# Second factors of a feature-interaction kernel read back from a DRAM scratch instead of being selected by matmuls

## The diff under test

The features of a tile are kept in float32 and repeated three times along the partitions when they are turned, so that 117 partitions hold every feature as a first factor directly (`xa`). Each turned chunk is stored four times in succession to a DRAM scratch (`keep`), and the second factors of a step are 128 consecutive rows of it, at an offset that grows by three a step (`fetch`, one step each for the first two, later two steps in one transfer, one in the last). A step has 117 rows, and the last step of a chunk is a step like the others. There are direct steps in the first tile only; the third and fourth tiles look up ten small tables instead of six, and their one-hot work is spread over the first steps. Gathers are no longer tied to steps: a fill of 64 columns stands between every two of them. The diagonal copies are written in another order of dimensions, and turning the next tile starts at step 14 of 28 instead of 25.

```diff
-DIRECT = [[1, 4], [2, 5], [], []]
+DIRECT = [[1, 4], [], [], []]
-LOOKS = [19, 19, 6, 6]
+LOOKS = [19, 19, 10, 10]
+BLOCKS = P // F
+SHIFTS = F // 2 + 1
+PT = -(-SHIFTS // BLOCKS)
+XP = BLOCKS * F
+SHIFT0 = BLOCKS - 1
+ROUNDS = -(-(P + SHIFT0 + BLOCKS * (PT - 1)) // F)
+B_CUTS = [0, 2, 4, 6, PT]
+B_FIRST = 2
+B_LEAD = 5
+X_AT = [[]] + [[14, 15, 16, 17]] * (TILES - 1)
+KEEP_AT = [18, 21, 24, 27]
-        diag = sb("diag", [P, 2, 2, SUBS, SB, GW], f32r)
+        diag = sb("diag", [P, 2, SB, 2, SUBS, GW], f32r)
...
         @block.gpsimd
-                        if (step := release(bt, number)) > 0:
-                            pool.wait_ge(product, step)
+                        if sent:
+                            nc.gpsimd.memset(pad[:], 0.0).then_inc(rested, 1)
+                            pool.wait_ge(rested, sent)
                         nc.gpsimd.indirect_dma_start(
...
         @block.sync
+            def keep(i):
+                bt, c = divmod(i, CPT)
+                sp.dma_start(turned_x[bt, :, :, c * CH:(c + 1) * CH].rearrange("k n c -> n k c"),
+                             xa[0:F, bt % 2, c * CB:(c + 1) * CB, :].rearrange("p b d -> p (b d)").unsqueeze(1).broadcast_to(
+                                 [F, ROUNDS, CH])).then_inc(x_kept[i], 16)
+            def fetch(i, t, end, there):
+                bt, c = divmod(i, CPT)
+                rows = turned_x[bt].rearrange("k n c -> (k n) c")
+                first = rows[SHIFT0 + BLOCKS * t:SHIFT0 + BLOCKS * t + P, c * CH:(c + 1) * CH]
+                (row, _), (one, _) = first.ap
+                sp.dma_start(xb[:, t:end, :],
+                             bass.AP(first.tensor, first.offset, [[row, P], [BLOCKS * row, end - t], [one, CH]])
+                             ).then_inc(there, 16)
+            def fetch_part(i, k):
+                if i:
+                    sp.wait_ge(product, PT * (i - 1) + B_CUTS[k + 1])
+                if k == 0:
+                    sp.wait_ge(x_kept[i], 16)
+                fetch(i, B_CUTS[k], B_CUTS[k + 1], b_in[k])
...
+            def widen(bt, k):          # ScalarE: features repeated three times, turned order
+                nc.scalar.activation(moved[:, :, :, first - SHIFT0:hi - SHIFT0],
+                                     mine[:, :, first:hi].unsqueeze(1).broadcast_to([P, BLOCKS, D, hi - first]),
+                                     ACT.Copy).then_inc(widened, 1)
...
             def multiply(s):
-                dve.wait_ge(selected, s + 1)
+                elif t in B_CUTS:
+                    k = B_CUTS.index(t)
+                    dve.wait_ge(b_in[k], 16 * (i + (k > 0)))
                 nc.vector.tensor_tensor(target,
                                         xa[0:rows, bt % 2, c * CB:(c + 1) * CB, :].rearrange("p b d -> p (b d)"),
-                                        b_bank[s % B_RING][0:rows, :], ALU.mult).then_inc(product, 1)
+                                        xb[0:rows, t, :], ALU.mult).then_inc(product, 1)
...
             def layer1(s):
-                elif t == PT - 1:
-                    nc.tensor.matmul(bank[:], w0_rest[:], z_hi[0:REST_ROWS, slot, :],
-                                     start=False, stop=True).then_inc(l1_used, 1)
...
-            def select(s):
-                nc.tensor.matmul(b_bank[s % B_RING][0:ROWS[t], :], sel[:, t, 0:ROWS[t]], columns(bt, c),
-                                 start=True, stop=True).then_inc(selected, 1)
```

More of the change, by code:

```diff
@@ L54 @@
 Z_RING = Z_LAG + 2
-LEAD = 1
 RING = LAG + 2
@@ L58 @@
 LOOK_MAX = 1250
-LOOKS = [19, 19, 6, 6]
+LOOKS = [19, 19, 10, 10]
 LOOK_SPLIT = 9
 IDS_GROUP = 4
[L62 to L66, removed]
+CUTS = [19, 34]
+MATCH_RING = [4, 4, 5, 5]
+FIRST = 1
+EARLY = 5
+MATCH_AT = [[], [], [0, 0, 0, 0, 0, 1, 2, 3], [5, 5, 6, 7, 8, 9, 10, 11, 12, 13]]
+LOOK_AT = [[], [], [0, 0, 0, 0, 0, 2, 3, 4], [6, 7, 7, 8, 9, 10, 11, 12, 13, 14]]
+REST_COLS = 64
 W1_PIECES = 3
-W0_AT = 2
+W1_FROM = 2
 COPY_XI = PT - 1 + LAG
@@ L87 @@
 H1T, H2T = HID1 // P, HID2 // P
-CTX_CHUNK = 6
+CTX_CHUNK = 7
+CTX_LOAD = CTX_CHUNK * PT + 3
 CTX_AT = 9 * PT
 CTX_ROWS = 96
-XJ = 2
+XQ = 4
+XD = D // XQ
 def direct(s):
@@ L205, in lodge @@
[L205 to L210, removed]
+        homes = {"g": g_mem, "xa": xa[:, :, :, :].rearrange("p k b d -> p (k b d)"),
+                 "w1": w1_sb[:, :, :].rearrange("p m o -> p (m o)"), "z": z[:, :, :].rearrange("p k c -> p (k c)"),
+                 "wt1": wt1_sb[:, :, :].rearrange("p k h -> p (k h)"), "wt2": wt2_sb[:, :, :].rearrange("p k h -> p (k h)")}
@@ L255, in build @@
         mlp_in = sem("mlp_in")
-        gathered = {key: sem(f"gathered{key[0]}_{key[1]}") for key in split_no}
+        gathered = [[sem(f"gathered{bt}_{k}") for k in range(len(groups[bt]))] for bt in range(TILES)]
+        widened = sem("widened")
         ctx_zeroed = sem("ctx_zeroed")
@@ L261, in build @@
         zero_src = sem("zero_src")
[L262 to L266, removed]
+        rested = sem("rested")
+        turn_filled = [sem(f"turn_filled{k}") for k in range(len(turn_banks))]
+        turn_taken = [sem(f"turn_taken{k}") for k in range(len(turn_banks))]
+        x_kept = [sem(f"x_kept{i}") for i in range(CHUNKS)]
+        b_in = [sem(f"b_in{j}") for j in range(len(B_CUTS) - 1)]
+        first_in = [sem(f"first_in{j}") for j in range(B_FIRST)]
         xt_hi_done = sem("xt_hi_done")
@@ L298, in build @@
                 fills[0].append(("xt", i, 0))
-            for k, at in enumerate(X_AT):
-                if bt + 1 < TILES and v == at:
-                    fills[k].append(("x", bt + 1, k))
+            if bt + 1 < TILES:
+                for q, at in enumerate(X_AT[bt + 1]):
+                    if v == at:
+                        fills[2 + q % 2].append(("x", bt + 1, q))
             if (i := chunk_at(s, TURN_XI)) is not None:
                 fills[1].append(("xi", i, 0))
[L304 to L307, removed]
         fill = {job: (k, n) for k, jobs in enumerate(fills) for n, job in enumerate(jobs)}
@@ L313, in after, with features_there, widened_by @@
             return sems[k], n + 1
+        def features_there(engine, i):
+            bt, c = divmod(i, CPT)
+            if i == 0:
+                for k in range(2):
+                    engine.wait_ge(*after(turn_taken, "c", 0, k))
+            elif c == 0 or i == 1:
+                for q in (XQ - 2, XQ - 1):
+                    engine.wait_ge(*after(turn_taken, "x", bt, q))
+        def widened_by(bt):
+            return len(groups[0]) + bt + len(WRAPS) * (bt + 1)
         GATE = [0, 3 * P, B]
         MLP_MM = H1T + H2T + 1
-        mlp_bank = [*b_bank, l1_bank[0], s2_bank, *b_bank]
+        mlp_bank = [*x_bank, l1_bank[0], s2_bank, *x_bank]
         @block.gpsimd
@@ new lines, in fetch_part @@
+            def fetch_part(i, k):
+                bt, c = divmod(i, CPT)
+                if i:
[3 more added lines that the diff above has]
+                fetch(i, B_CUTS[k], B_CUTS[k + 1], b_in[k])
+            features_there(sp, 0)
+            keep(0)
+            sp.wait_ge(x_kept[0], 16)
+            for t in range(B_FIRST):
+                fetch(0, t, t + 1, first_in[t])
+            for k in range(1, len(B_CUTS) - 1):
+                fetch_part(0, k)
@@ new lines, in _ @@
+            features_there(sp, 1)
+            for c in range(1, CPT):
+                keep(c)
+            for s in range(LAST):
+                bt, v = divmod(s, SPT)
+                if bt + 1 < TILES and v in KEEP_AT:
+                    c = KEEP_AT.index(v)
+                    if c == 0:
+                        features_there(sp, CPT * (bt + 1))
+                    keep(CPT * (bt + 1) + c)
+                for i in range(1, CHUNKS):
+                    for k, t in enumerate(B_CUTS[:-1]):
+                        if s == max(0, PT * i + t - B_LEAD):
+                            fetch_part(i, k)
+                if s == CTX_LOAD:
@@ L402, in take_xt, with take_ids @@
                                      ACT.Copy).then_inc(xt_hi_done, 1)
[L404 to L410 removed]
+            def take_ids(job):
+                t, j = ids_jobs[job]
+                lo, hi = ids_groups[t][j]
+                act.wait_ge(ids_turned, job + 1)
+                k = next(k for k, look in enumerate(looks) if look[0] <= t < look[0] + 2 and look[1] <= lo < look[2])
+                nc.scalar.activation(ids16[k][:, t - looks[k][0], lo - looks[k][1]:hi - looks[k][1], :],
+                                     ids_banks[job % len(ids_banks)][0:LOOK_P, 0:(hi - lo) * P].rearrange(
+                                         "p (n b) -> p n b", b=P),
+                                     ACT.Copy).then_inc(ids_taken, 1)
@@ new lines, in widen @@
+            def widen(bt, k):
+                lo, hi = groups[bt][k]
+                if lo < LOOKS[bt]:
+                    act.wait_ge(embedded, (2, 4, 5, 6)[bt])
+                if hi > LOOKS[bt]:
+                    act.wait_ge(gathered[bt][k], 16 * (hi - max(lo, LOOKS[bt])))
```

(182 more changed lines are left out.)

377 lines of the change are left out of this document (140 added, 237 removed).

## The computation

```python
e  = stack([tbl_f[ids[:, f]] for f in range(39)], axis=1)       # b, m, d
z  = einsum('bmd,bnd->bdmn', e, e).reshape(b, d, 39 * 39)
x1 = einsum('bdp,po->bod', z, W0)                               # 128 outputs
z  = einsum('bmd,bnd->bdmn', e, x1).reshape(b, d, 39 * 128)
x2 = einsum('bdp,po->bod', z, W1)
h  = concat([sum(x1, -1), sum(x2, -1), dense_ctx], axis=1)      # 272 wide
y  = relu(relu(h @ W_top1 + b_top1) @ W_top2 + b_top2) @ W_top3
```

## Where the time went without the edit

| what | before |
|---|---|
| time, median of 3 runs (lowest to highest) | 270.4 us (269.16 to 271.51) |
| profiled execution: its own time / its span | 269.92 us / 268.0 us |
| TensorE busy / weight loads | 243.1 us (91%) / 183.7 us |
| VectorE, ScalarE, GpSimd busy | 188.9, 138.2, 113.5 us |
| granted TensorE clock, mean | 0.949 of full speed |
| DMA moved / mean rate | 10.36 MB / 39 GB/s |

### Its profile

One profiled execution on the slowest core, in us unless ns is written; L12 is line 12 of the kernel. 1 busy time (PEld: TensorE's weight loads), 2 busy tenths in 40 slices (PEclk: granted clock), 3 DMA queues, 4 the chain that ended last, 5 costly groups with the idle time before them and its releaser, 6 DMA issues.

```text
span 268.0 us, 4824 instructions
## 1 busy us (share of the span) xinstructions
PE 243.1 (91%) x1736; PEld 183.7 (69%) x1736; DVE 188.9 (70%) x324; ACT 138.2 (52%) x267; POOL 113.5 (42%) x110
## 2 busy tenths in 40 slices
PE   4866747599998999999999999999999999999996
PEld 4755635255567556678767878786777878876695
DVE  1599992999992799987199999837989876510001
ACT  4860103346556486563668577555756664453202
POOL 4778850577775577777867685000000000000000
PEclk9995975579999999999999999999999999999999
DMA  4660010054515145122211112010101101010000
GB/s 84 178 158 13 7 9 0 8 110 78 136 14 118 40 67 146 18 27 22 44 16 24 23 15 29 9 16 5 24 8 20 19 6 21 6 26 2 0 0 3
DMA packets 31090, 10.36 MB, mean 39 GB/s; under 512 B 21098, under 2 KB 30346, under 8 KB 31066
## 3 DMA queue, kind: packets, MB, share of 16 engines
q1 hardware_dynamic: 27674, 9.17, 15.4%
q0 software_dynamic: 3392, 0.88, 4.1%
HBM read 7.41 MB, written 0.00 MB: 28 GB/s over the span
## 4 chain that ended last, share of the span: by engine, by line
PE 71%; DVE 18%; issue 4%; DMA 3%; ACT 2%; SPq 0%; DVEq 0%; ACTq 0%
PE s_bank L855 13%; PE b_bank L795 9%; PE l_bank L816 6%; PE l_bank L818 6%; PE l_bank L817 6%; PE l_bank L810 4%; PE g_bank L840 3%; PE g_bank L841 3%; PE g_bank L842 3%; DMA g<-small 3%; DVE z L627 3%; PE xi_bank L825 3%; PE b_bank L880 3%; PE turn_bank L751 2%; PE xi_bank L751 2%
## 5 line engine op out<-in xcount | busy, mean ns | idle before, releaser
L331 POOL DMA_INDIRECT feat<-tbl,ids_sb x106 | 113.3, 1069 | 51.5 <-DVE z L627 25.0
L627 DVE TENSOR_TENSOR z<-xa,b_bank 128x512 f32<-128x512 f32 (+1 forms) x112 | 75.9, 682 | 30.3 <-ACT xa L392 16.4
L438 ACT ACTIVATE z_hi<-z 128x512 fp32r<-128x512 f32 (+1 forms) x96 | 60.6, 631 | 31.1 <-DVE z L627 30.5
L641 DVE TENSOR_TENSOR z_lo<-z,z_hi 128x512 fp32r<-128x512 f32 x80 | 54.7, 685 | 0.0
L795 PE MATMUL b_bank<-xs,sel 117*128 117x512 bf16 (+1 forms) x112 | 45.2, 406 | 6.7 <-DVE z L627 4.7
L855 PE MATMUL s_bank<-g,w_sb 128*128 128x128 f32 x312 | 46.2, 277 | 0.0
L855 PEld LDWEIGHTS s_bank<-g,w_sb 128*128 128x128 f32 x312 | 41.8, 191 | 1.9 <-issue 1.3
L816 PE MATMUL l_bank<-z_hi,w_hi 128*128 128x512 f32 x80 | 37.9, 474 | 0.0
L446 ACT ACTIVATE g<-g_bank 128x320 f32<-128x320 f32 x64 | 27.7, 432 | 19.4 <-PE g_bank L842 19.0
L795 PEld LDWEIGHTS b_bank<-xs,sel 117*128 117x128 bf16 (+1 forms) x112 | 11.5, 103 | 38.1 <-issue 19.0
L818 PE MATMUL l_bank<-z_hi,w_lo 128*128 128x512 f32 x80 | 31.9, 398 | 0.0
(11 more groups left out here) (125 smaller groups left out, 316.7 us busy)
## 6 DMA issues: line engine op xcount, KB each, us to landing
diag<-xt SPq DMA_DIRECT2D x128, 20.0 KB
w_sb<-w SPq DMA_DIRECT2D x3, 832.0 KB, 5.6
feat<-tbl,ids_sb POOLq DMA_INDIRECT x106, 2.4
wt_sb<-wt SPq DMA_DIRECT2D x2, 512.0 KB
g<-small SPq DMA_DIRECT2D x1, 859.4 KB
g<-small SPq DMA_DIRECT2D x1, 500.0 KB
w0p<-w_pair SPq DMA_DIRECT2D x1, 448.0 KB
w0m<-w_mirror SPq DMA_DIRECT2D x1, 448.0 KB
```

Of the source, the lines that this page charges most:

```text
L331: nc.gpsimd.indirect_dma_start(feat[:, bt % 2, 0, n * D:(n + 1) * D], None, tables[order[n]], bass.IndirectOffsetOnAxis(ids_sb[:, bt, orde ...
L438: nc.scalar.activation(z_hi[0:rows, s % RING, :], z[0:rows, at, :], ACT.Copy).then_inc(rounded, 1)
L627: nc.vector.tensor_tensor(target, xa[0:rows, bt % 2, c * CB:(c + 1) * CB, :].rearrange("p b d -> p (b d)"), b_bank[s % B_RING][0:rows, :], ...
L641: nc.vector.tensor_sub(low[first:rows, s % RING, :], z[first:rows, SPLITS[s] % Z_RING, :], z_hi[first:rows, s % RING, :].bitcast(f32)).the ...
```

## Measured

New time over old: 1.181, so slower.

The changed kernel takes 322.0 us (median of ten runs, 316.8 to 326.2) against 270.1 us before: 1.181 times as long (95% interval 1.173 to 1.189). Forecast was 259 us.

The account below looks back on a forecast made before the run. The prediction took TensorE to bound the steady part, with VectorE the next limit. Steps falling from about 190 to about 178 us, 10 to 12 us saved net, gave 259 us, 8 times in 10 between 249 and 269.

Parts of the forecast that it names:

- the two engines: Steady steps: TensorE loses its selecting matmuls, VectorE becomes the next limit; both nearly full, about 178 us instead of 190.
- the 175 us estimated: VectorE's work in the steps: multiplies and remainders 148 us, with splits of xi and x and late matches 175 us.
- the 10 to 12 us forecast: Whole kernel: net saving, with steps taking about 178 us instead of about 190.
- a term put at nothing: SyncE's queue: the prediction has no term for the diagonal copies or their place among fetches and stores.
- what selecting freed: TensorE: selecting matmuls go, 9% of the chain that ended last, 24 us, and the matmuls making the first factor.
- the wait at tile starts: VectorE at tile starts: most of 16.4 us waiting for turned features goes, in part overlapping with the 24 us.
- the start: Before the first multiply, at 45.8 us: fewer matches and splits against store, fetch and slower gathers; unchanged or 2 us later.
- The named danger: Transfers between DRAM and chip: 14 us a chunk against some 11 of compute, about 303 us; slower by over 1% 0.14.
- Issuing ahead: Fetches of second factors: issued five steps ahead, so the latency part of the transfers is expected to be hidden.

## Looking back

### Why the prediction was wrong

The change costs 48.9 us (0.181 of 270). The main cause is work and transfers around the multiplies that moved to a worse place, not the multiplies: the diagonal copies, which land late (17.9 us when left out), ScalarE's widening of the next tile (14.3 us), the bytes fetched back from DRAM (6.1 us with 16 of 128 rows fetched), and slower gathers (2.2 us without the fills, too little to tell from the scatter). With all four left out the kernel took 267.4 us, 0.991 of the time before.

- **Right in kind, too large in size: the two engines.** The prediction had the selecting matmuls go and VectorE become the next limit, with all steps together taking about 178 us instead of 190. The selecting matmuls went: from the first to the last multiply TensorE was busy 153.9 us with the four cuts, 174.9 us before. VectorE ran its 112 multiplies and 104 remainders at 684 and 685 ns, but was busy 152 us there and not the 175 us estimated; with the four cuts both engines were busy nearly nine tenths of the steps. So cut, the steps took 172.9 us instead of 181.9: 9 us saved, more than that in the last two tiles (80.8 us instead of 93.5) and a loss of 5 us in the first. That is near the 10 to 12 us forecast, but in a kernel that leaves out work which the change needs.
- **The step that failed, a term put at nothing: the diagonal copies.** The prediction counted what selecting freed and what fetches added, and passed over eight small copies a chunk, which make the block-diagonal features for layer 2 out of the turned features `xt`. Their issue moved from one uninterrupted run (5.1 us) to four places between fetches and stores in SyncE's queue (9.0 us in one chunk). They must land before the chunk after next writes `xt`, and before TensorE forms `g`. ScalarE waited 41.6 us for them. Turning the features into `xt` four steps later only moved the wait to TensorE (24.0 us) and took 6.8 us off; leaving the copies out from the third chunk on took 17.9 us off.
- **Half right: the wait at tile starts would mostly go.** VectorE waited 16.4 us for turned features before, and the prediction expected most of it to be saved by turning half a tile earlier. That wait is gone from VectorE's waits after the change. A stop of like size came in the middle of the tiles, which the sum had at nothing: ScalarE now repeats the features three times in one operation of 3.25 us with four small ones behind it, ahead of its rounding, and TensorE waited 11.1 us for them. With this left out from the second tile on, the kernel took 14.3 us less.
- **Wrong: the start.** "There or 2 us later" was the forecast; the first multiply came 6.3 us later and the second chunk 13.1 us later (68.7 against 55.6 us). A store and a fetch lie in series ahead of the first multiply, without the fills between gathers it came 2.9 us earlier, and the second chunk waits for three stores issued together that took 9.6 us, then 7.1 us for its fetch. With all cuts the second chunk still began 7.7 us later than before, since its own store and the first chunk's fetches stayed.
- **The named danger pointed the right way for the wrong reason.** The prediction's strongest way to the other side, a transfer bound of 14 us a chunk, would have given 303 us, 19 us under the measured time. An eighth of the fetched rows took only 6.1 us off, and with the diagonal copies left out full fetches kept up with chunks that start 10.1 us apart. Issuing ahead did hide most of the latency, as argued: VectorE waited 13.5 us in all on some 65 fetches, of which the full ones took 5.6 us to land. What it did not do is keep other transfers in the same queue on time.
- **The end gave back some.** From the last multiply to the end it took 44.3 us with all cuts instead of 40.3; TensorE had 262 matmuls left at that point instead of 237.

What makes the copies late is not fully separated: SyncE's order, their landing among large fetches, or the wait until TensorE has used the copies of two chunks before. With fetches issued by ScalarE instead, the wait for the copies fell to 16.9 us, but 9.5 us was all that the kernel gained: waits on fetches rose to 21.5 us, and SyncE stood 104 us ahead of copies for TensorE to be done with earlier ones (91 us in the kernel before, where no engine then waited for copies). No run issued the copies at an earlier step with the fetches left where they are. Nor does a run separate what the lower granted clock cost by itself (0.866 of full speed on the mean, 0.916 with all four cuts, 0.949 before).

### What to carry to other kernels

When a change puts large transfers into a queue, list the small transfers that already live there and price their new place: when each may be issued, what it stands behind, and which buffer waits for it. An operation that a change adds to an engine with idle time can cost its full length if that engine's next instruction, in order, is one that others wait for: here 4.8 us a tile for 3.8 us of copying. And where a cut uncovers too little, several causes may each hold a part: here four cuts together took off 51 us where the sum of the single ones was 40.

### What the runs showed of the hardware

A ScalarE copy with a repeated, strided source took 3.25 us for 1,776 elements a partition, 1.83 ns each, where its rounding of 512 took 629 ns, 1.23 ns each.

The granted TensorE clock fell after stops. TensorE stood still from 97.4 to 104.0 us, and the clock was 0.50 of full speed (its level of 1.2 GHz) from 101.6 to 108.4 us; from 231.4 us on TensorE was busy 83.8 of 86.6 us and the clock stayed at 1.00 (2.4 GHz). The kernel before held 1.00 from 60 to 200 us. A layer 1 matmul (z_lo) took 429 ns on the mean instead of 396.

VectorE's multiplies and remainders last about 0.68 us each in the trace and start 0.60 us apart when nothing holds them up (119.16, 119.76, 120.36 us), so adding up their durations gives more time than they need.

A fill of 64 columns with its hand-over made the gathers' interval about 1.39 us in quiet stretches instead of 1.25, and while VectorE was matching ids (24 to 31 us) a gather took 1.49 us instead of 0.95.
